# Transposes of probabilities and normalised tiles moved from TensorE to the DMA queue of SyncE, in an attention and feed-forward layer

**Trace summary.** One profiled execution on the slowest core, in us unless ns is written; L12 is line 12 of the kernel. 1 busy time (PEld: TensorE's weight loads), 2 busy tenths in 40 slices (PEclk: granted clock), 3 DMA queues, 4 the chain that ended last, 5 costly groups with the idle time before them and its releaser, 6 DMA issues.

```text
span 1121.5 us, 18043 instructions; the slowest of 8 cores (1117.3 to 1121.5 us)
## 1 busy us (share of the span) xinstructions
PE 1082.0 (96%) x5513; PEld 483.8 (43%) x5624; DVE 799.8 (71%) x1238; ACT 484.8 (43%) x628; POOL 435.7 (39%) x459
## 2 busy tenths in 40 slices
PE   4899999998999999999999999999999999999997
PEld 2454455554444444444444444444444444444443
DVE  3670255545787777887787888787888787787786
ACT  4342433335444444444444444444444444444442
POOL 5220011115262625343452616262534435261654
PEclk9999999999999999999999999999999999999999
DMA  9904000022404041231404040404223040404024
GB/s 186 265 1 75 1 1 1 1 38 39 76 1 75 3 74 26 51 49 28 76 2 75 1 76 1 76 10 66 33 44 60 17 76 1 75 2 76 1 114 187
DMA packets 25721, 57.78 MB, mean 52 GB/s; under 512 B 2848, under 2 KB 2848, under 8 KB 25376
## 3 DMA queue, kind: packets, MB, share of 16 engines
q0 software_dynamic: 21024, 39.86, 22.5%
q1 hardware_dynamic: 4608, 16.78, 4.3%
HBM read 88.08 MB, written 8.39 MB: 86 GB/s over the span
## 4 chain that ended last, share of the span: by engine, by line
PE 93%; DMA 3%; issue 2%; DVE 1%; ACT 0%; POOL 0%; DVEq 0%; ACTq 0%; SPq 0%; POOLq 0%
PE PS L486 69%; PE PS L412 5%; PE PS L452 5%; PE PS L397 5%; PE PS L386 4%; PE PS L478 4%; DMA wv_bf<-wvT 2%; PE PS L372 1%; DMA x_t<-x 1%; PE PS L442 1%; DVE x_t L647 0%; POOL wv_bf L189 0%; PE PS L427 0%; DVE U L647 0%; DVE xl_fm L699 0%
## 5 line engine op out<-in xcount | busy, mean ns | idle before, releaser
L647 DVE TENSOR_TENSOR x_t<-PS,x_t 128x512 f32<-128x512 f32 x640 | 439.1, 687 | 166.2 <-PE PS L486 164.6
L838 ACT ACTIVATE h<-PS 128x2048 bf16<-128x2048 f32 x128 | 240.3, 1877 | 193.2 <-PE PS L478 193.2
L486 PE MATMUL PS<-T,h 128*128 128x512 bf16 x1017 | 262.0, 380 | 1.1 <-issue 0.8
L266 POOL TENSOR_TENSOR T<-wlo 128x512 bf16<-128x512 bf16 x64 | 71.9, 1149 | 302.4 <-DVE S L679 302.4
L266 POOL TENSOR_TENSOR T<-whi,T 128x512 bf16<-128x512 bf16 x120 | 139.0, 1189 | 57.5 <-DVE S L679 55.3
L795 ACT COPY x_t<-PS 128x512 f32<-128x512 f32 x128 | 74.6, 583 | 187.3 <-PE PS L486 187.3
L486 PEld LDWEIGHTS PS<-T,h 128*128 128x128 bf16 x1024 | 95.0, 98 | 120.4 <-issue 15.4
L486 PE MATMUL PS<-whi,h 128*128 128x512 bf16 x494 | 129.9, 380 | 1.6 <-DVE U L647 0.6
L486 PE MATMUL PS<-whi,S 128*128 128x512 bf16 x500 | 129.7, 379 | 0.9
L486 PE MATMUL PS<-wlo,S 128*128 128x512 bf16 x500 | 129.9, 379 | 0.6
L486 PE MATMUL PS<-T,S 128*128 128x512 bf16 x501 | 130.0, 379 | 0.6
(11 more groups left out here) (92 smaller groups left out, 995.4 us busy)
## 6 DMA issues: line engine op xcount, KB each, us to landing
wlo<-wcT POOLq DMA_DIRECT2D x64, 256.0 KB, 6.8
whi<-wcT POOLq DMA_DIRECT2D x64, 256.0 KB, 11.1
x_t<-x SPq DMA_DIRECT2D x16, 512.0 KB, 15.2
y<-x_t SPq DMA_DIRECT2D x16, 512.0 KB, 3.2
wv_bf<-wvT POOLq DMA_DIRECT2D x8, 256.0 KB, 16.3
wk_bf<-wkT POOLq DMA_DIRECT2D x8, 256.0 KB, 28.5
abA<-abp POOLq DMA_DIRECT2D x1, 1024.0 KB, 10.5
abB<-abp POOLq DMA_DIRECT2D x1, 1024.0 KB, 14.7
```

The source lines that it names most:

```text
L266: i = e.tensor_tensor(out=out[:, z, :], in0=a[:, z, :], in1=b[:, z, :], op=ALU.subtract)
L486: i = e.matmul(bank(bk), A[:, z, j * 128:(j + 1) * 128], B[:, z, :], start=(first and z == 0), stop=(z == 3), skip_group_check=True)
L647: e.tensor_tensor(out=acc, in0=bank(bk), in1=acc, op=ALU.add).then_inc(v_cpe, 1)
L838: e.activation(out=h[Bk % 2][:, R % 2, :, :, :].rearrange("p z s t -> p z (s t)"), in_=bank(bk, 4).rearrange("p (z k) -> p z k", k=512), f ...
```

**Starting point.**

| | us |
|---|---|
| time, median of 3 runs | 1148.29 |
| lowest and highest | 1121.93 and 1166.93 |
| the profiled execution's own time | 1123.46 |
| its span | 1121.5 (other cores 1117.3 to 1118.5) |
| TensorE (PE) busy | 1082.0 (96%) |
| VectorE (DVE) busy | 799.8 (71%) |
| ScalarE (ACT) busy | 484.8 (43%) |
| GpSimd (POOL) busy | 435.7 (39%) |
| chain that ended last | PE 93%, DMA 3%, issue 2%, DVE 1% |

**Reference program.**

```python
# x: [8, 2048, 1024] f32, one batch element per core; W: [2048, 1024]
def _L0_attn_ref(x, W):
    kv = x @ W.T
    K, V = (kv[..., :d], kv[..., d:])
    scores = jnp.einsum('bqd,bkd->bqk', x, K) + mask        # causal mask
    attn = jax.nn.softmax(scores, axis=-1)
    return x + jnp.einsum('bqk,bkd->bqd', attn, V)
def _L0_ffn_ref(x, rail_maker, rail_up_proj, w_cproj):
    xr = x.reshape(b, t, RAILS, RAIL_W)                      # 64 rails of 16
    y = jnp.einsum('btri,hrij->bthrj', xr, rail_maker)       # 4 heads
    z = jnp.einsum('bthrj,hrkj->bthrk', y, rail_up_proj)
    h = jax.nn.gelu(z.reshape(b, t, -1), approximate=False)  # 16384 wide
    return h @ w_cproj.T
x = x + _L0_attn_ref(_layernorm(x, axis=-1), L0_attn_W)
x = x + _L0_ffn_ref(_layernorm(x, axis=-1), ...)
```

**Patch.** The sixteen tiles of probabilities, the sixteen tiles of the second norm and the input tiles 10 to 15 are transposed by `dma_start_transpose`, issued by SyncE in one ordered stream: first the six input tiles, then in turn the probabilities of tile q and the norm tile q-5. The transposes on TensorE and the copies out of PSUM for these tiles are gone. Waits on the copies become waits on the DMA's semaphores, and the exponentials of tile q now wait for the values of tile q-3.

```diff
@@ names and order in SyncE's program
+    def of_tile(q):
+        return 16 * (q // 2 + 1)
...
+    NP = 10
...
+        for q in range(NP, NT):
+            e.wait_ge(a_xl, q + 1)
+            e.dma_start_transpose(out=xl_fm[:, :, q * 128:(q + 1) * 128],
+                                  in_=xlroll[:, q % 4, :]).then_inc(d_l1[q], 16)
+        for q in range(NT + 5):
+            if q < NT:
+                e.wait_ge(a_exp, q + 1)
+                if q >= 2:
+                    e.wait_ge(p_pv, q - 1)
+                e.dma_start_transpose(out=PT_of(q)[:, 0:q + 1, :],
+                                      in_=P_of(q)[:, 0:(q + 1) * 128]).then_inc(d_pt[q % 2], 16)
+            if q >= 5:
+                t = q - 5
+                e.wait_ge(g_xl2, t + 1)
+                e.dma_start_transpose(out=xl_fm[:, :, t * 128:(t + 1) * 128],
+                                      in_=xl2(t)).then_inc(d_l2[t], 16)
...
@@ def g_norm2(e, q):
         if q >= 4:
-            e.wait_ge(p_lnT2, q - 3)
+            e.wait_ge(d_l2[q - 4], 16)
...
@@ def tensor_program(e):
         for q in range(3, NT):
-            if q + 1 < NT:
+            if q + 1 < NP:
                 t_norm_transpose(e, q + 1)
-            e.wait_ge(v_lnTe, q + 1)
+            if q < NP:
+                e.wait_ge(v_lnTe, q + 1)
+            else:
+                e.wait_ge(d_l1[q], 16)
...
-            if 1 <= q <= NT:
-                t_prob_transpose(e, q - 1)
...
-            if q >= 4:
-                e.wait_ge(g_xl2, q - 3)
-                e.wait_ge(v_lnTe2, q - 4)
-                e.wait_ge(a_pte, pt_count(q - 2) + 1 if q <= NT else pt_count(NT - 1))
-                t_transpose(e, 6, xl2(q - 4), p_lnT2)
...
-                if Bk == 0 and j == 0:
-                    e.wait_ge(g_xl2, 15)
-                    e.wait_ge(v_lnTe2, 14)
-                    t_transpose(e, 6, xl2(14), p_lnT2)
...
-                if Bk == 0 and j == 1:
-                    e.wait_ge(g_xl2, 16)
-                    e.wait_ge(a_gelu, 4)
-                    t_transpose(e, 4, xl2(15), p_lnT2)
...
@@ def t_prob_values(e, q):
-        for b in range(pt_banks(q)):
-            e.wait_ge(a_pte, pt_count(q) - pt_banks(q) + b + 1)
...
+        e.wait_ge(d_pt[q % 2], of_tile(q))
+        for kt in range(q + 1):
...
@@ def t_rails(e, R, bk):
         if R == 2:
             e.wait_ge(v_x2, NT)
-            e.wait_ge(v_lnTe2, 15)
-        if R == 4:
-            e.wait_ge(v_lnTe2, NT)
-        if R == 0:
-            e.wait_ge(v_lnTe2, 10)
+        if u == 0 and k == 0:
+            for q in (2 * b, 2 * b + 1, 2 * b + 8, 2 * b + 9):
+                e.wait_ge(d_l2[q], 16)
...
@@ def vector_program(e):
         for q in range(3, NT):
-            v_norm_out(e, q)
+            if q < NP:
+                v_norm_out(e, q)
...
-            if q >= 4:
-                v_norm2_out(e, q - 4, 6)
...
@@ def v_S2, v_S4 (S3 of block 1 waits for d_l2[13] in the same way)
+        if Bk == 1:
+            e.wait_ge(d_l2[14], 16)
...
+        if Bk == 0:
+            e.wait_ge(d_l2[12], 16)
+        if Bk == 1:
+            e.wait_ge(d_l2[11], 16)
...
@@ def scalar_program(e):
-            if q >= 4:
+            if q >= 4 + NP:
+                e.wait_ge(d_l1[q - 4], 16)
+            elif q >= 4:
                 e.wait_ge(p_lnT, q - 3)
...
-            if q >= 1:
-                a_prob_out(e, q - 1)
...
@@ def a_exp_rows(e, q):
+        if q >= 3:
+            e.wait_ge(p_pv, q - 2)
...
```

More of the change, by code:

```diff
@@ L110, in build_nc @@
     d_y = sem("d_y")
+    d_pt = [sem("d_pt0"), sem("d_pt1")]
+    d_l1 = [sem("d_l1_%d" % q) for q in range(NT)]
+    d_l2 = [sem("d_l2_%d" % q) for q in range(NT)]
     g_const, g_iota, g_mz, g_mask = sem("g_const"), sem("g_iota"), sem("g_mz"), sem("g_mask")
@@ L115, in build_nc @@
     p_lnT, p_vmm, p_kmm = sem("p_lnT"), sem("p_vmm"), sem("p_kmm")
-    p_smm, p_pt, p_pv = sem("p_smm"), sem("p_pt"), sem("p_pv")
-    p_md, p_lnT2, p_rmm, p_cpz = sem("p_md"), sem("p_lnT2"), sem("p_rmm"), sem("p_cpz")
+    p_smm, p_pv = sem("p_smm"), sem("p_pv")
+    p_md, p_rmm, p_cpz = sem("p_md"), sem("p_rmm"), sem("p_cpz")
     v_eye, v_bn, v_aggr, v_ve = sem("v_eye"), sem("v_bn"), sem("v_aggr"), sem("v_ve")
@@ L121, in build_nc @@
     v_x2, v_bn2, v_aggr2 = sem("v_x2"), sem("v_bn2"), sem("v_aggr2")
-    v_lnTe, v_lnTe2, v_cpe = sem("v_lnTe"), sem("v_lnTe2"), sem("v_cpe")
+    v_lnTe, v_cpe = sem("v_lnTe"), sem("v_cpe")
     v_T, v_u = sem("v_T"), sem("v_u")
@@ L126, in build_nc @@
     a_ln, a_rstd, a_ngm, a_nmr, a_xl = sem("a_ln"), sem("a_rstd"), sem("a_ngm"), sem("a_nmr"), sem("a_xl")
-    a_ke, a_exp, a_pte = sem("a_ke"), sem("a_exp"), sem("a_pte")
+    a_ke, a_exp = sem("a_ke"), sem("a_exp")
     a_ln2, a_ngm2, a_nm2 = sem("a_ln2"), sem("a_ngm2"), sem("a_nm2")
@@ L429, in t_rail_weights @@
         i.then_inc(p_md, 1)
[L431 to L436, removed]
-        if q >= 4:
-            e.wait_ge(v_lnTe2, q - 3)
-        for b in range(pt_banks(q)):
[L440 to L443, removed]
     def t_prob_values(e, q):
@@ L447, in t_prob_values @@
             e.wait_ge(v_x2, q)
-        for b in range(pt_banks(q)):
-            e.wait_ge(a_pte, pt_count(q) - pt_banks(q) + b + 1)
[L450 to L454, removed]
+        e.wait_ge(d_pt[q % 2], of_tile(q))
+        for kt in range(q + 1):
+            for eh in range(2):
+                i = e.matmul(bank(4 + eh), PT_of(q)[:, kt, :],
+                             vt[:, kt, eh * 512:(eh + 1) * 512],
+                             start=(kt == 0), stop=(kt == q))
         i.then_inc(p_pv, 1)
@@ L604, in vector_program @@
                 v_drain(e, pi, 1, 0, x_t[:, tt, 0:512])
-                if Bk == 0 and j == 0:
-                    v_norm2_out(e, 14, 6)
                 if 1 <= Bk < NB - 1 and j == 1:
@@ L640, in vector_program @@
                 if Bk == 0 and j == 1:
-                    v_norm2_out(e, 15, 4)
                     v_S4(e, 1)
@@ L661, in v_S3 @@
         if Bk == 1:
-            e.wait_ge(p_lnT2, 14)
+            e.wait_ge(d_l2[13], 16)
         e.tensor_tensor(out=S3[i][:], in0=A11(i), in1=A21(i), op=ALU.subtract).then_inc(v_s3, 1)
@@ L695, in v_norm_out @@
                       in_=PSb[:, po:po + 1024].rearrange("p (c k) -> p c k", k=128)).then_inc(v_lnTe, 1)
[L697 to L700, removed]
     def v_values_out(e, qt):
@@ L762, in scalar_program @@
                 a_norm2(e, q - 3)
-        a_prob_out(e, NT - 1)
         a_norm2(e, NT - 3)
@@ L810, in a_exp_rows @@
                      bias=negmax[:, q:q + 1], accum_out=rsum[:, q:q + 1]).then_inc(a_exp, 1)
[L812 to L820, removed]
     def a_norm2(e, q):
```

**Forecast.** TensorE was taken to bound the kernel from the first value products to the first output products. 1122 less 17.6 us of transposes, less 5 of copy waits, plus 4.5 of new waiting gave about 1104 us, range 1092 to 1150.

**After the run.** Run time went down by 1.2%.

The changed kernel takes 0.9878 of the time of the kernel before, 95% interval 0.9861 to 0.9894: 13.7 us of 1122.03 us (the median before, now of five runs). In three of its five executions one die ran at a granted clock of 0.815 to 0.872, which makes the plain median 1269.91 us, and the ratios here leave such executions out; the other two took 1107.71 and 1108.2 us. The profiled execution took 1108.2 us.

A forecast was written before the change was run, and what follows sets the result against it.

The forecast's parts named there:

- TensorE bounds the stages that lose the transposes: First value products to first output products: TensorE busy 49.7 and 49.6 of 50 us, so removed work shortens the run.
- 0.056 us each was reckoned: Attention: 136 transposes of probabilities leave TensorE at 0.056 us each, 7.7 us in all.
- 11 x 0.45 = 4.95 us reckoned: Norm tiles before the last scores, from 0.45 us per tile of eight transposes; 22 input and norm tiles give 9.9 us.
- The transposes by DMA are hidden as long as a block of 128x128 costs under about 0.5 us: Attention: 264 blocks in one DMA queue fit into some 150 us if each costs under about 0.5 us.
- The strongest rival: Attention: 0.9 us a DMA block, 240 us for 264 blocks, time near 1200 us; slower by over 2% had chance 0.28.
- Three or four waits for copies fall away, perhaps 5 us: Near the end of attention: TensorE no longer waits for copies out of PSUM, perhaps 5 us saved.
- the last probabilities cost 3 to 5 us of new waiting for their DMA: End of attention: only tile 14's values hide the last probabilities' DMA while output weights load; 3 to 5 us added.
- The two terms of waits: End of attention: 5 us saved from waits for copies, 4.5 us added for the last probabilities' DMA.

**Why the prediction was right in its main part, and where it missed.**

The kernel came out 13.7 us faster, ratio 0.9878 with the interval 0.9861 to 0.9894; 1104 us was forecast and the kernel took about 1108. That is 1.2%, so it fell within 2% (chance 0.34) and not in the likeliest class, faster by over 2% (0.38). The main cause of the gain is that 312 transposes left TensorE, the engine that bounds the stages in question, and that the DMA queue which does them now is in time for it: the stretch from the first to the last score product alone fell by 10.0 us. Point by point:

- **TensorE bounds the stages that lose the transposes.** Right. Between the first and the last score product the time fell from 137.3 to 127.3 us on every core. With the transposes of the probabilities alone put back on TensorE it was 132.1 us, so they are worth 4.8 us there (0.056 us each was reckoned, 5.9 us for 105; it is 0.046), and the norm tiles 5.2 us (11 x 0.45 = 4.95 us reckoned). The value stage fell by 3.0 us in the median, with 6 x 0.45 = 2.7 reckoned; its length scatters by more than that from run to run, but between the first product of tile 10 and the last value product, where four tiles' transposes went, the time fell by 1.8 us, from 22.3 to 20.5, or 0.45 a tile.
- **The transposes by DMA are hidden as long as a block of 128x128 costs under about 0.5 us.** Right. A tile of 8 blocks landed 3.1 us after its issue in the median, 0.4 us a block, and TensorE waited for no DMA from 100 to 300 us on any core. One norm tile per core took 10.9 to 13.4 us, beside loads of weights, and nothing on TensorE was waiting for it. The queue moved 6.04 MB in 35.5% of the DMA engines' time between 150 and 250 us, which makes an estimated 170 GB/s while it is at work (6.04 MB in 35.5 us), and all queues together held the engines at 0.37 and 0.65 of the time in the two halves of that stretch. The Trainium skill (DMA: Bandwidth & Descriptors, Latency and other measured facts) gives 261 GB/s for a transposing DMA with a non-contiguous middle dimension; the rate here is lower, and the measured one decides. The strongest rival, that the transposing DMA takes 0.9 us a block and the time ends near 1200 us, did not come about.
- **Three or four waits for copies fall away, perhaps 5 us, and the last probabilities cost 3 to 5 us of new waiting for their DMA.** This is the step that failed, in its place and its cause. Before, from the last scores into the first two output blocks, TensorE waited for copies three times, 1.8 + 1.0 + 0.7 = 3.5 us, and 0.9 us for a drain, in which VectorE adds a tile's values from PSUM to `x_t`. After, it waits there for drains alone, 1.5 + 3.0 + 1.6 = about 6.0 us. So the waits grew by 1.6 us, where the prediction had them fall by 0.5 (5 less 4.5). The DMA was not what waited: the probabilities of the last tile landed at the latest 8.4 us after their issue, beside the weight loads, and with VectorE's drain moved forward the values of tile 15 began 1.5 us sooner, with the drain still the last thing they waited for. In the last two rounds there are no scores to run while VectorE drains the values of the tile before, and the drain of tile 14 also stood behind two subtractions that wait for GpSimd. The transposes had filled part of these gaps. Between the last scores and the first output product 55 transposes (3.1 us) went, the waits grew from 2.7 to 4.4 us, and the stretch fell from 26.6 to 25.0 us where the clock stayed up, on one core of eight.
- **The granted clock, which the prediction left out.** The stand-still of 3.0 us, ahead of the values of tile 15, brought the clock to 0.50 on seven of eight cores, the lower of its two levels, 1.2 GHz, and the 32 products behind it took 8.6 to 10.0 us instead of 7.08. That took back the other 1.6 us: the median of that stretch stayed at 26.7 us. With twelve unused products put into that gap and nothing else changed, all eight cores kept 7.1 us and the stretch was 25.0 to 25.1 us instead of 25.0 to 28.0.
- **Moving the drain forward is no cure by itself.** With the drain of tile 14 ahead of the two subtractions the stretch from the last scores to the first output product took 23.6 us, but the output stage 834.2 to 834.9 us on seven cores instead of 832.1: VectorE did the postponed work there, TensorE stood for 2.1 to 2.5 us in the first output block, and the clock fell behind that gap. The whole kernel had ratio 0.9875. With ten unused products in that gap too, the output stage was 832.7 to 833.2 us, and last round and output together took at most 856.8 us on any core, against up to 860.1 us in the changed kernel.

So the stretches add up to 13.3 of the 13.7 us: 3.0 + 10.0 us from time taken off TensorE ahead of the last scores, as reckoned within a microsecond, 0.4 us in the output stage, and nothing between the last scores and the first output product, where waits took one half of the transposes' time and the clock the other. For those two stretches the prediction had counted 4.0 us of transposes and about 5 us of waits, less 4.5 us of new ones. The two terms of waits nearly cancel, so that both were wrong hardly shows in 1104 us; that the new waits for drains came near the size put down to the DMA is luck.

**What to carry to other kernels.**

Taking filler work off the bounding engine pays in full only where other work of that engine still covers the latencies of its neighbours. At the ends of a software pipeline, where scores or the like run out, the removed work was part of what hid a drain, and part of its gain stays behind there as waiting: here 1.7 us of 3.1. Look at those rounds one by one, and at the order of the draining engine's program: what blocks a drain that TensorE needs is a candidate to go behind it, if it does not hold up the next drain there, as it did here. A gap of TensorE costs more than its length if the clock falls after it, and gaps of 2.1 to 3.0 us were enough here on most cores; those of 1.5 to 1.8 us cost no core its clock.

**What the runs showed of the hardware.**

- **One gap, two outcomes.** The stand-still of 3.0 us halved the clock on seven cores and left it at 1.00 on core 1 in the same execution. With the probabilities' transposes put back on TensorE, a gap of 2.2 us ahead of the same products cost five of eight cores 1.7 us (8.77 instead of 7.08 us).
- **VectorE and GpSimd slowed one another.** T1 to T4 are subtractions of blocks of the output weights, T1 and T3 on GpSimd, T2 and T4 on VectorE. T2 and T4, two bf16 inputs of 128x2048 from SBUF, took 1.23 us each before: T2 began when GpSimd's T1 was done, and T4 ran beside a GpSimd operation with one tensor input, a norm, which took 2.26 us instead of the 1.46 us of the next one. After the change they took 2.08 and 1.99 us beside GpSimd's T3, and T3's four operations took 6.42 us instead of 4.49. The Trainium skill (GPSIMD Engine Reference, Key points) says that GpSimd shares its SBUF interfaces with VectorE and that instructions with two SBUF inputs contend; this trace agrees, though the 1.23 us of T4 show that VectorE's side need not be the one that pays. Before (core 4) and after (core 0):

```profile
267.68 1.23 DVE L652 TENSOR_TENSOR T<-whi,T 128x2048 bf16<-128x2048 bf16 x1 [1.39 <-POOL T L266]
268.96 2.26 POOL L249 TENSOR_SCALAR xlroll<-x_t,rstd,nmr 128x1024 bf16<-128x1024 f32 x1 [1.46 <-ACT nmr L830]
269.01 1.23 DVE L656 TENSOR_TENSOR T<-whi,T 128x2048 bf16<-128x2048 bf16 x1
...
271.19 4.49 POOL L266 TENSOR_TENSOR wlo<-whi,wlo 128x512 bf16<-128x512 bf16 x4
```

```profile
253.13 2.08 DVE L637 TENSOR_TENSOR T<-whi,T 128x2048 bf16<-128x2048 bf16 x1 [2.60 <-POOL T L284]
254.11 6.42 POOL L284 TENSOR_TENSOR wlo<-whi,wlo 128x512 bf16<-128x512 bf16 x4
```

- **A transposing DMA inside SBUF lands soon, but not always.** 256 KB (128x1024 bf16) landed 3.1 us after issue in the median, from the queue that had also carried the input. Beside weight loads one such tile per core took 10.9 to 13.4 us, and the last tile of probabilities, 512 KB, 6.5 to 8.4 us.
